# The constants' loads put ahead of the first two weight matrices on one DMA queue

**Profiler page.** How to read it: one execution, slowest core, us unless ns; L and a number is a source line. 1 busy time by engine, 2 the same in 40 slices (tenths; PEclk the granted TensorE clock), 3 DMA queues, 4 the chain that set the end, 5 groups by cost and what they waited for, 6 DMA issues and landing times.

```text
span 988.1 us, 12910 instructions; the slowest of 8 cores (981.7 to 988.1 us)
## 1 busy us (share of the span) xinstructions
PE 751.0 (76%) x4246; PEld 299.5 (30%) x4288; DVE 579.3 (59%) x740; ACT 435.9 (44%) x580; POOL 42.9 (4%) x83
## 2 busy tenths in 40 slices
PE   0022799996999787877787878785999399297998
PEld 0021344442333222222222222221333144143443
DVE  2066354455554575666657584845777887056487
ACT  2055332231333686868686868670544233022200
POOL 1300001000000000000220000000000100101000
PEclk9999999998999898989998999995999599698999
DMA  9823035531000000000690000001000600600633
GB/s 193 149 91 124 22 82 98 109 86 33 1 5 2 6 7 6 9 4 9 89 306 6 7 6 6 6 7 45 1 1 1 86 1 1 85 1 12 116 149 150
DMA packets 21121, 52.30 MB, mean 53 GB/s; under 512 B 3360, under 2 KB 5408, under 8 KB 21056
## 3 DMA queue, kind: packets, MB, share of 16 engines
q0 software_dynamic: 10816, 24.20, 13.6%
q1 hardware_dynamic: 8704, 23.07, 7.5%
q10 hardware_dynamic: 1536, 4.20, 1.9%
HBM read 47.26 MB, written 8.39 MB: 56 GB/s over the span
## 4 chain that ended last, share of the span: by engine, by line
PE 51%; DVE 15%; ACT 13%; DMA 11%; issue 6%; POOL 2%; DVEq 0%; ACTq 0%; POOLq 0%; SPq 0%
ACT er L491 11%; PE psO L505 10%; DVE denl L523 5%; PE psA L474 5%; PE psO L402 4%; PE psO L766 3%; DMA swp<-qraw 3%; PE psB L598 3%; PE psA L352 3%; PE psB L352 2%; PE psA L402 2%; PE psA L598 2%; DMA xri<-x 2%; PE psB L402 2%; DMA wa<-wq 2%
## 5 line engine op out<-in xcount | busy, mean ns | idle before, releaser
L523 DVE RECIPROCAL denl<-psO 64x1024 f32<-64x1024 f32 x32 | 209.9, 6561 | 120.3 <-PE psO L513 119.7
L505 PE MATMUL psO<-er,vsb 128*64 128x512 bf16 (+3 forms) x640 | 181.7, 364 | 74.8 <-ACT er L491 49.9
L491 ACT ACTIVATE er<-psA 128x1024 bf16<-128x1024 f32 (+1 forms) x160 | 150.2, 939 | 132.1 <-PE psA L479 96.1
L513 PE MATMUL psO<-er,ones 128*64 128x512 bf16 (+3 forms) x640 | 187.3, 374 | 0.0
L491 ACT ACTIVATE er<-psB 128x1024 bf16<-128x1024 f32 (+2 forms) x160 | 136.0, 850 | 11.8 <-PE psB L488 7.7
L505 PEld LDWEIGHTS psO<-er,vsb 128*64 128x64 bf16 x640 | 47.7, 108 | 144.6 <-issue 138.1
L320 PE MATMUL psO<-idb,hs 128*128 128x128 bf16 x128 | 16.0, 307 | 91.5 <-DMA mukb<-muk 50.9
L479 PE MATMUL psA<-qt,kt 64*128 64x512 bf16 (+1 forms) x160 | 61.0, 381 | 0.0
L474 PE MATMUL psA<-qt,kt 64*128 64x512 bf16 (+1 forms) x160 | 61.0, 381 | 0.0
L418 DVE TENSOR_TENSOR swp<-swp,sinb 128x2048 bf16<-128x2048 bf16 x16 | 19.6, 1226 | 67.3 <-DMA swp<-qraw 59.8
L479 PE MATMUL psB<-qt,kt 64*128 64x512 bf16 (+2 forms) x160 | 56.4, 353 | 0.4
(11 more groups left out here) (129 smaller groups left out, 1195.2 us busy)
## 6 DMA issues: line engine op xcount, KB each, us to landing
xri<-x SPq DMA_DIRECT2D x16, 512.0 KB, 3.8
ax<-x POOLq DMA_DIRECT2D x16, 512.0 KB, 11.1
out<-ax SPq DMA_DIRECT2D x16, 512.0 KB, 2.8
swp<-qraw ACTq DMA_DIRECT2D x24, 128.0 KB, 2.3
swp<-qraw SPq DMA_DIRECT2D x24, 128.0 KB, 2.6
wa<-wq POOLq DMA_DIRECT2D x8, 256.0 KB, 13.8
wb<-wk POOLq DMA_DIRECT2D x8, 256.0 KB, 10.3
wa<-wv POOLq DMA_DIRECT2D x8, 256.0 KB, 10.5
```

Source lines behind the costliest of these rows:

```text
L491: A("act", (lambda sreg=sreg, es=es, w=w: lambda sc: sc.activation(es[:, :].rearrange("p (a b) -> p a b", a=2)[:, :, 0:w], sreg[:, :].rear ...
L505: lambda t: t.matmul(psO[0:64, ocol + rel:ocol + rel + w], E_v[:, 1024 * J + 64 * h:1024 * J + 64 * h + 64], es[:, ecol:ecol + w], start=( ...
L513: lambda t: t.matmul(psO[64:128, ocol + rel:ocol + rel + w], ones128[:, 0:64], es[:, ecol:ecol + w], start=(J == 0), stop=(J == nJ - 1), t ...
L523: A("dve", (lambda psO=psO: lambda v: v.reciprocal(DENl[64:128, :], psO[64:128, :]))(), reads=[otokA, otokB], writes=["denl"], name=f"rcp{ ...
```

**Timings so far.**

| | before |
|---|---|
| time, median of 3 runs | 990.68 us (988.7 to 990.71) |
| profiled execution | 989.64 us |
| span of the slowest core (4) | 988.1 us |
| granted TensorE clock, mean of a core | 0.943 to 0.950 |
| PE busy, share of the span | 751.0 us, 76% |
| DVE busy | 579.3 us, 59% |
| ACT busy | 435.9 us, 44% |
| DMA, share of the chain that ended last | 11% |

**Task.**

```python
# one transformer layer, B = 8, T = 2048, C = 1024, 16 heads of 64
h = layernorm(x)
q, k, v = rope(split(h @ Wq)), rope(split(h @ Wk)), split(h @ Wv)
attn = softmax(where(causal, (q @ k.T) * d**-0.5, -inf))
x = x + merge(attn @ v) @ Wo + bo
h = layernorm(x)
h_prev = concat([zeros, h[:, :-1]])                 # the token before
xr = mu_r * h + (1 - mu_r) * h_prev
xk = mu_k * h + (1 - mu_k) * h_prev
x = x + sigmoid(xr @ W_r) * (square(relu(xk @ W_k)) @ W_v)
```

**Change tried.** The block that issues the loads of Wq and Wk, with its helper, goes behind the block that issues the constants. The queue's batches are then `cst`, `wq`, `wk`. Nothing else is changed.

```diff
-    def wload(dst, dcol, src_t, srow, tok, after=()):
-        def f(g):
-            return g.dma_start(dst[:, dcol:dcol + 1024], src_t[srow:srow + 128, :])
-        return ("sp", f, list(after), [tok])
-
-    for cb in range(CC):
-        e, f, rd, wr = wload(WA, 1024 * cb, wq_t, 128 * cb, f"waq{cb}")
-        A("sp", f, reads=rd, writes=wr, is_dma=True, name=f"ld_wq{cb}", batch="wq")
-    for cb in range(CC):
-        e, f, rd, wr = wload(WB, 1024 * cb, wk_t, 128 * cb, f"wbk{cb}")
-        A("sp", f, reads=rd, writes=wr, is_dma=True, name=f"ld_wk{cb}", batch="wk")
-
     A("sp", lambda g: g.dma_start(cosb[:, :], cos_t.ap()), writes=["cosb"], is_dma=True, name="ld_cos", batch="cst")
...
     A("sp", lambda g: g.dma_start(idb[:, :], id_t.ap()), writes=["idb"], is_dma=True, name="ld_id", batch="cst")
...
     A("sp", ld_mu(mukb, muk_t), writes=["mukb"], is_dma=True, name="ld_muk", batch="cst")
     A("dve", lambda v: v.memset(ones128[:, :], 1.0), writes=["ones"], name="ones")
+
+    def wload(dst, dcol, src_t, srow, tok, after=()):
+        def f(g):
+            return g.dma_start(dst[:, dcol:dcol + 1024], src_t[srow:srow + 128, :])
+        return ("sp", f, list(after), [tok])
+
+    for cb in range(CC):
+        e, f, rd, wr = wload(WA, 1024 * cb, wq_t, 128 * cb, f"waq{cb}")
+        A("sp", f, reads=rd, writes=wr, is_dma=True, name=f"ld_wq{cb}", batch="wq")
+    for cb in range(CC):
+        e, f, rd, wr = wload(WB, 1024 * cb, wk_t, 128 * cb, f"wbk{cb}")
+        A("sp", f, reads=rd, writes=wr, is_dma=True, name=f"ld_wk{cb}", batch="wk")
```

**Predicted.** GpSimd's load queue was taken to bound the start, with the identity behind Wq and Wk. Pair 7 at 79.5 instead of 97.0 us starts the projection 17.5 us sooner; 990.7 less 17 gives about 973.5 us, range 965 to 979.

**Effect.** The edit saved 1.8% of the run time.

| | before | after |
|---|---|---|
| time, median | 989.87 us | 972.02 us |
| ratio, 95% interval | 1 | 0.9817 [0.9803, 0.9831] |
| span of the slowest core | 988.1 us (core 4) | 971.9 us (core 0) |
| first projection starts, slowest core | 107.7 us | 91.0 us |
| first projection starts, median of 8 cores | 106.0 us | 87.9 us |

The kernel is 1.8% faster, by about 18 us. All of it lies ahead of the first projection; behind that the traces of the two slowest cores have the same length. Medians are of all runs, and ratios leave out the few in which a part of the chip showed a lower clock and took longer (of the changed kernel one, at 1004.24 us).

A forecast was written before the change was run, and what follows sets the result against it.

The forecast's parts named there:

- The identity is there early and "the stop is gone": Kernel start: with constants first, the identity is there at about 10 us, and normalization no longer stops until 52 us.
- more x loads now share the DMA engines with weights: Kernel start, the cost in return: a pair loaded beside Wq came 12 us after the one before, against 4 us alone.
- The sum, pair by pair: x loads before the first projection: pairs 1 to 4 at 13, 28, 42, 55 us, then 8.2 us each; pair 7 at 79.5.
- The early terms: First x pairs after the start: pair 1 put at 13 us and pair 2 at 28 us.
- Everything behind it follows in the same order: From the first projection on: all work follows 17.5 us sooner, in the same order.
- The microsecond set aside for TensorE's clock: Behind the projection's start: perhaps a microsecond of the gain lost where TensorE's clock falls later.
- The three buffers for normalized tiles fill, and the normalization stops: Kernel start before the change: full buffers stop normalization after two pairs, by about 23 us; next statistics after 52 us.
- The way to no gain: Loads beside weights take 12 us until 65 us, a pair costs 16; about 990 us; chance within 0.2% 0.03.
- a row that shows them side by side: Profile row for x loads: a pair loaded beside Wq came at 19.4 us, 12 us after the one before at 7.4.
- a row without x loads beside them: Constants at the kernel's start: priced at the 8 us that their issue and landing took before, so there at about 10 us.

**Why the prediction was right.**

The forecast was 973.5 us in a range of 965 to 979, a gain of 17 us; the kernel takes 972.0 us, against 989.9 before (ratio 0.9817 [0.9803, 0.9831]). The main cause is the time at which a 32 KB identity matrix arrives. The transposes of the normalized tiles need it; it stood near the end of GpSimd's queue, behind Wq and Wk, and VectorE waited 29.6 us at one stretch for the first transposes. Shown by two runs: the old order with the identity's load alone put first took 970.8 us, and the new order with the identity's load alone put last took 992.6 us.

- **The identity is there early and "the stop is gone".** Right. VectorE's wait for the transposes fell from 30.4 to 0.9 us, and the first transposes came at 19.1 us instead of 50.9, then waiting for a normalized tile and not for the identity.
- **In return, "more x loads now share the DMA engines with weights".** Right, and the reason why 29.5 us of wait taken away gave only about 17. The x tiles are loaded in pairs of 1 MB, and VectorE's wait for them rose from 17.0 to 29.9 us on the slowest core. With Wk held until all of x had landed, two pairs took 3.7 and 3.4 us instead of 7.3 and 8.3, and the kernel took 963.4 us, 8.6 us below the changed kernel. What Wq and the constants cost the three pairs before these, no run separates. The Trainium skill, page "DMA: Bandwidth & Descriptors", section "Issuing engines are not separate DMA queues", says that transfers started by different engines run on the same 16 DMA engines and interleave. The trace agrees: from 37 to 57 us the DMA engines' share was 0.98 in the changed kernel with SyncE's and GpSimd's loads together, and 0.47 with Wk held.
- **The sum, pair by pair.** The forecast had pairs 1, 2, 3, 4 and 7 of the x tiles at 13, 28, 42, 55 and 79.5 us; on the slowest core their first statistics came at 17.9, 32.0, 43.6, 56.0 and 80.8. The early terms were 4 to 5 us short, since the first two pairs beside the constants were priced too low: the very first pair's statistics start at 11.7 us on this core, against 7.4 before, and pair 1 is late by 4.9. The constants, put at about 10 us from their 8 us alone, landed at about 15.6 beside x, and Wq near 37 instead of 32. Pair 2 kept to its term, 14.1 us behind pair 1 where 15 were forecast, and carried the error on. By pair 4 the error was 1 us, because pairs 3 and 4 came at intervals of 11.5 and 12.5 us instead of the forecast's 14 and 13. Two errors of opposite sign cancelled, so that the sum came out within 1.5 us is in part luck; on the median of the eight cores pair 7 came at 77.5 us.
- **"Everything behind it follows in the same order."** Right: 880.4 us from the first projection to the end before, 880.9 after, at a mean granted clock of 0.94 over that stretch in both. The microsecond set aside for TensorE's clock was not seen as a change of the clock.
- **"The three buffers for normalized tiles fill, and the normalization stops."** Wrong as the cause of the stop, and without effect on the sum. The ring did fill, and ScalarE, which writes it, waited 28.7 us; but that was not what held the kernel. With four buffers ScalarE went on at 24.1 instead of 52.0 us, and the old kernel still took 989.2 us (ratio 0.9993 [0.998, 1.0007]), with the fourth tile's statistics at 52.7 us. VectorE's instructions came in program order, and behind the third tile's statistics stands the copy of the first tile's transposes, which waits for TensorE and so for the identity. Nor had two pairs been worked on before the stop, as the forecast said, but three tiles.

The way to no gain that the forecast named, each pair at 16 us beside the weights until these end at 65 us, did not come about: the pairs loaded beside weights followed each other at 14.1, 11.5 and 12.5 us, and from 56 us on, beside no weights, at 7.7 to 9.4.

**What to carry to other kernels.**

What a load's place in a queue costs was set here by the program order of its readers and not by its bytes: 32 KB behind two weight matrices held up an engine for 29.6 us, since one instruction that needed it stood ahead of all later work. Once such a stop is gone, look at what runs in the time won; here it was the loads of x, which now shared the DMA engines with both weight matrices, and holding back the one that is not read before 148 us (Wk) was worth another 8.6 us. The gain at the start of this kernel could be forecast as a sum of landing times. The x loads beside weights were priced by a row that shows them side by side, and came within 3 us of their terms; the constants were priced by a row without x loads beside them, and there the sum was 4 to 5 us short.

**What the runs showed of the hardware.**

- The same small load took about three times as long beside large ones. The 32 KB identity took 1.9 to 3.2 us from issue to landing on the eight cores (1.9 to 2.1 on six of them) with no other load of its core beside it (issued last, behind Wk), and 5.4 to 6.4 us when it was issued together with the first x pair. The Trainium skill, page "DMA: Bandwidth & Descriptors", section "Anatomy of one DMA — SWDGE (gpsimd) path", gives 2.0 us plus bytes over 436 GB/s, which would be an estimated 2.1 us; the load alone agrees on six of the eight cores, the one beside x does not.
- Beside the same other loads, the first x pair lands at different times on different cores. In the changed kernel its first statistics start at 7.0 to 11.7 us on the eight cores; the core with 11.7 is also the one whose first projection starts last (91.0 us, against a median of 87.9) and whose span is the longest. With Wk held, where the loads up to that time are the same, they start at 7.6 to 10.4 us. What decides this no run shows.
